# A one-column exponential behind the next gate's high half, at the end of ScalarE's part of a tile

### What is the reference?

```python
proj = jnp.einsum('bsd,od->bso', h, in_proj_w)
gate = proj[..., :D_INNER]
...
hBC = jax.nn.silu(causal_conv(hBC, conv_w, conv_b))
...
L = jnp.exp(segsum(Ac))
M = jnp.einsum('bcihn,bcjhn->bcijh', Ch, Bh) * jnp.transpose(L, (0, 2, 3, 4, 1))
Y_diag = jnp.einsum('bcijh,bcjhp->bcihp', M, hc)
...
yg = y * jax.nn.silu(gate)
```

### Which lines change?

A tile of one column is added, and ScalarE takes, as its last instruction in each tile but the last one of a group, the exponential of one column that holds the constant -0.5. Its output is read by nothing. Fifty-six of the 64 tiles get it: the first and the six looped tiles of each of the 8 groups.

```diff
         rg, _ = put("rms_factor", [P, NT], F32)
+        tl, _ = put("table_loader", [P, 1], F32)
 
         class Mixture:
...
                     act.wait_ge(rawg_in, 16 * (t + 2))
                     apart(act)
                     hi(raw_g, WTg, wtg_hi)
+                    if not end:
+                        act.activation(tl[:], half[:, 0, 0:1], ACT.Exp)
```

### What did one profiled run look like?

One profiled execution on the slowest core, in us unless ns is written; L12 is line 12 of the kernel. 1 busy time (PEld: TensorE's weight loads), 2 busy tenths in 40 slices (PEclk: granted clock), 3 DMA queues, 4 the chain that ended last, 5 costly groups with the idle time before them and its releaser, 6 DMA issues.

```text
span 1623.9 us, 35775 instructions
## 1 busy us (share of the span) xinstructions
PE 1598.4 (98%) x9704; PEld 1344.6 (83%) x9704; DVE 1224.1 (75%) x2334; ACT 1113.3 (69%) x2179; POOL 854.6 (53%) x560
## 2 busy tenths in 40 slices
PE   8989999999999999999999999999999999999998
PEld 7778888888888888888888888888888888888876
DVE  7888865887668874888748896588857887488855
ACT  6878935887278853888448882688627885388933
POOL 3167831777137760577507773277714776067820
PEclk9999999999999999999999999999999999999999
DMA  3254302443034420444014430244203432044301
GB/s 111 62 166 152 123 7 85 133 126 111 14 104 141 132 63 14 149 119 150 21 57 132 139 121 18 90 124 140 86 13 112 147 119 61 14 152 134 105 14 52
DMA packets 71996, 154.86 MB, mean 95 GB/s; under 512 B 8960, under 2 KB 25472, under 8 KB 71936
## 3 DMA queue, kind: packets, MB, share of 16 engines
q1 hardware_dynamic: 71936, 154.22, 30.6%
HBM read 151.57 MB, written 2.62 MB: 95 GB/s over the span
## 4 chain that ended last, share of the span: by engine, by line
PE 93%; DVE 3%; ACT 2%; issue 1%; DMA 1%; POOL 0%; DVEq 0%; SPq 0%; ACTq 0%; POOLq 0%
PE psP L448 47%; PE psD L739 21%; PE psD L676 7%; PE psX L683 6%; PE psX L639 5%; PE psX L618 3%; PE psR L456 1%; DVE hidT L1291 1%; PE psP L470 1%; DMA cs_rows<-running_sums 0%; PE psX L760 0%; ACT normed_first L821 0%; PE psX L463 0%; ACT residual L821 0%; PE psR L436 0%
## 5 line engine op out<-in xcount | busy, mean ns | idle before, releaser
L448 PE MATMUL psP<-hT_hi,wt_hid 128*128 128x512 f32 x1008 | 344.5, 403 | 0.0
L448 PE MATMUL psP<-hT_hi,wt_gate 128*128 128x512 f32 x1024 | 332.4, 395 | 4.9 <-DVE hidT L1291 4.9
L739 PE MATMUL psD<-wo_hi,yg_split 128*128 128x512 f32 x1024 | 327.2, 394 | 0.0
L1021 ACT ACTIVATE scores<-scores,neg_cs_tok 128x128 f32<-128x128 f32 x1024 | 319.0, 390 | 0.8
L1291 DVE SCALAR_TENSOR_TENSOR hidT<-psP,conv_w,hidT 128x511 f32<-128x511 f32 x378 | 282.0, 748 | 39.1 <-ACT hidT L807 14.5
L1675 POOL TENSOR_SCALAR_AFFINE_SELECT scores<-cs_rows 128x1024 f32<-128x1024 f32 x128 | 152.5, 1213 | 252.9 <-PE psD L676 193.4
L997 ACT ACTIVATE yg_split<-yg 128x512 fp32r<-128x512 f32 x128 | 79.9, 631 | 279.6 <-PE psD L739 225.0
L1706 POOL TENSOR_TENSOR hid_dt_decay<-hid_dt,decay_tok 128x384 f32<-128x384 f32 x128 | 104.0, 833 | 291.8 <-DVE hid_dt L1452 250.5
L448 PEld LDWEIGHTS psP<-hT_hi,wt_gate 128*128 128x128 f32 x1024 | 192.4, 188 | 44.6 <-DVE hidT L1291 3.2
L739 PEld LDWEIGHTS psD<-wo_hi,yg_split 128*128 128x128 f32 x1024 | 193.4, 189 | 41.5 <-DVE yg_split L1419 1.2
L448 PEld LDWEIGHTS psP<-hT_hi,wt_hid 128*128 128x128 f32 x1008 | 189.5, 188 | 37.3
(11 more groups left out here) (211 smaller groups left out, 2820.4 us busy)
## 6 DMA issues: line engine op xcount, KB each, us to landing
cs_rows<-running_sums SPq DMA_DIRECT2D x128, 512.0 KB, 5.3
decay_rows<-running_sums SPq DMA_DIRECT2D x128, 192.0 KB, 3.4
raw_hid<-in_in_proj_t SPq DMA_DIRECT2D x66, 256.0 KB, 2.6
raw_gate<-in_in_proj_t SPq DMA_DIRECT2D x64, 256.0 KB, 5.6
wo_raw<-in_out_proj_t SPq DMA_DIRECT2D x64, 256.0 KB, 3.0
residual<-in_x SPq DMA_DIRECT2D x4, 512.0 KB, 5.2
raw_b<-in_in_proj_t SPq DMA_DIRECT2D x8, 256.0 KB, 2.7
raw_c<-in_in_proj_t SPq DMA_DIRECT2D x8, 256.0 KB, 2.8
```

The lines of the kernel that those rows point to most:

```text
L448: last = pe.matmul(dst, w, h[:, a, cols], start=(n == 0), stop=(n == 3 * KD - 1))
L739: mm = pe.matmul(psD[:, m % 2], y, w[:, kt], start=(hf == 0 and n == 0), stop=(hf == 1 and n == 11))
L1021: last_i = act.activation(LM[:, h, b, c], LM[:, h, b, c], ACT.Exp, bias=nct[:, k, bass.ds(2 * t + h, 1)])
```

### How long did it take before?

| | before |
|---|---|
| median of 3 runs | 1628.92 us (1626.42 to 1630.0) |
| profiled execution, its own time | 1625.83 us |
| its span | 1623.9 us |
| mean granted clock of TensorE, share of full speed | 0.997 |
| TensorE busy with matmuls | 1598.4 us (98%) |
| VectorE busy | 1224.1 us (75%) |
| ScalarE busy | 1113.3 us (69%) |
| GpSimd busy | 854.6 us (53%) |
| chain that ended last: TensorE, VectorE, ScalarE | 93%, 3%, 2% |
| table loads ahead of the exponentials (L1021) | 63, 1283 ns each |
| table loads ahead of SiLU (L1073) | 63, 1283 ns each |

### What was expected?

The prediction took TensorE to bound the kernel, its work unchanged, with perhaps 1 us of its 4.9 us of waits within the new order's reach. It gave 1628 us, between 1624.5 and 1632 us.

### Did it help?

The kernel needs nearly the same time, 0.31% less.

The changed kernel takes 1624.39 us (median of 11 runs, 1622.52 to 1627.4), against 1630.0 us (11 runs, 1626.42 to 1635.12) for the kernel before. The ratio is 0.9969, 95% interval 0.9958 to 0.9979: faster by 0.31%, about 5 us.

The account below looks back on a forecast made before the run.

Parts of the forecast that it names:

- The load moves and does not double: ScalarE's exponential table load goes ahead of the wait for GpSimd's mask; none added at the loop's top; some 50 us saved.
- The exponentials begin about 0.9 us earlier: On ScalarE, after the gate's high half: table load ends at about 715.6, one-column exponential at 715.8, against a start at 716.69.
- Almost none of that is on the path: Of ScalarE's some 50 us in 56 tiles almost nothing shortens the kernel, as TensorE's work stays the same.
- What can come back is perhaps 1 us, out of the 4.9 us that TensorE waits for the taps: TensorE's only sizeable wait in the projections is 4.9 us in five places; the new order reaches perhaps 1 us.
- the margins of one tile: Taps end 0.6 us before TensorE's gate needs their bank, scores 1.0 us before TensorE takes them; wider at best.
- The slower side, a second load at the loop's top: Old load stays, second added: exponentials 0.4 us late, about 1636 us; slower by over 0.2% had chance 0.09.

### Why was the prediction right about the mechanism and wrong about what the edit was worth?

The prediction was 1628 us, with 0.78 for no difference and 0.13 for faster. The kernel took 1624.39 us, just under the range that was given (1624.5 to 1632), and 0.31% less than before.

- **The load moves and does not double.** Right: 56 of the 63 loads ahead of the exponentials stand behind the gate's high half.
- **The exponentials begin about 0.9 us earlier.** Right: 1.42 us after the end of that half, against 2.38 us.
- **Almost none of that is on the path.** Right as far as the runs show. ScalarE's idle time ahead of the convolution taps rose from 58.5 to 103.7 us, so it now waits there for TensorE; and with the load put back behind the wait for the mask, so that the exponentials began 0.1 us later than before, the kernel was as fast (ratio to before 0.9972, against 0.9969 for the change).
- **What can come back is perhaps 1 us, out of the 4.9 us that TensorE waits for the taps.** This step failed: about 5 us came back. It took the waits of one profiled run for all that TensorE loses, and the margins of one tile for those of every tile. The loss in the groups' last tiles, 0.94 us in three of them in the profiled run, stood in that list only with its last 0.24 us each: the rest was spread over matmuls that started later than they could. And the sum had no term for what one more instruction in ScalarE's program does by its place alone, which is where the gain came from.
- **The slower side, a second load at the loop's top.** It did not come.

The main cause of the gain is the order of VectorE and GpSimd in the last tile of a group. VectorE's two subtractions for the output's input and GpSimd's add compete there. When GpSimd's add goes first (the bad order), VectorE's first subtraction takes 2.3 instead of 0.68 us, and TensorE loses 0.9 us behind it. With GpSimd held back in these tiles, and no other edit, the kernel before went to a ratio of 0.9972. With the bad order forced on the changed kernel all of its gain was lost (1.0015). The profiled run of before had three bad tiles, and after had none. As an estimate, a gain of about 5 us less the 0.8 us told below, at 0.9 us each, makes about five bad tiles in an ordinary run of before; two other kernels that gained nothing had four and five in their profiled runs.

What sets this order is not the table. In the code of the six middle groups, ScalarE's program pauses for up to 0.3 us ahead of the skip term (the channels times D) of the looped tiles, and an instruction more ahead of that place takes the pause out of the way. A single empty instruction at the head of the looped tiles gave a ratio of 0.9959, and the same one at their end, behind the pause, 0.9997. The change lengthens a group's program ahead of that place by one: it puts a load and an exponential at the end of the first tile, and takes the load from the head of the looped ones. With the pause the bad order came in 12 of 18 last tiles of middle groups, over the three kernels that have it and leave the order to itself, and without the pause in none of 24, over four kernels. The first and the last group, whose code is written out separately, show 0.21 to 0.22 us there and no bad order in any of these seven kernels.

The pause also costs something by itself: it holds up VectorE, GpSimd's mask and the taps of the next tile in turn, and in the third tile of each middle group TensorE's gate comes 0.13 us late, 0.8 us in all six. The empty instruction at the head wins this back too, so the early load isn't needed for it; whether the early load alone would win it back isn't shown, as no run has it with the pause left in.

Open is how the pause tips the order, or whether both come from something else that the added instruction moves. In the last tiles the starts of VectorE's and GpSimd's instructions, taken from the start of the add, agree to within about 5 ns between the tiles with either order and between kernels, so what decides lies under what the trace shows. Nor does any run show what ScalarE's sequencer does in the pause; that it is the fetch of instructions would be a guess. And one rival is left: the first group's code stands ahead of the middle groups' in ScalarE's program, so the empty instruction at the end of the looped tiles also stands once ahead of the pause, counted from the program's start, and the one at their head twice. Whether the place within a group counts or the shift of the whole program, by two or more instead of one, no run tells apart.

### What carries over to other kernels?

When a small edit gains more than its mechanism can, give the same place an instruction that does nothing, once ahead of and once behind the suspected spot, before the mechanism gets the credit. Where VectorE and GpSimd meet on SBUF operands near the critical path, set their order with a wait rather than leave it to chance: holding GpSimd back gave nearly the same gain (ratio 0.9972), with the pause in ScalarE's program and, in the changed kernel, without it (0.9975). A list of waits from one profiled run is no upper bound on what can be won; lay the starts of the bottleneck's instructions of two runs side by side.

### What did the runs show of the hardware that was not expected?

- One empty instruction in ScalarE's looped code moved the whole kernel by 0.41% (ratio 0.9959). With it went a pause of 0.07 to 0.3 us at a fixed place of ScalarE's program: 0.49 to 0.51 us (first looped tile) and 0.28 to 0.31 us (the others) of idle time ahead of one instruction, against 0.21 us.
- Two instructions of VectorE and GpSimd that met at the same offsets, to within some 5 ns, were served in either order; the first subtraction on VectorE took 0.68 or 2.33 us, and the add on GpSimd 3.27 or 2.06 us (1.85 us when it was held back until VectorE was done).
- In the opening, 2.48 us of waiting by TensorE were followed in the run after, not in the one before, by a stretch in part at the lower clock level (0.62 of full speed on the mean over 4.5 us, 1.6 us lost). Seven of the ten kernels' profiled runs show it (0.62 to 0.74), with and without the change, and three do not (1.00).
